# Biases as a matrix row, a moved table load, reordered projections and spectral steps, and VectorE on both halves of two border units

## The chip, the cores and the metric

One Trainium2 chip; the same program runs on its 8 cores, each on one image of a batch of 8. The time of a run is that of the slowest core, in device microseconds (us). Below, PE is TensorE, DVE is VectorE, ACT is ScalarE, POOL is GpSimd and SP is SyncE, which issues most of the DMAs.

## The reference

Four layers follow one another on an image of 16 x 16 tokens of 192 channels, all in float32.

```
L0: x += proj(attention(LN(x)));  x += W2 gelu(W1 LN(x) + b1) + b2
    # 12 heads of 16, windows of 14 x 14 (the image is padded to 28 x 28, so 4 windows),
    # relative positions added to the scores, softmax over 196 keys
L1: x += hid @ W2 + b2,  hid = h * sigmoid(1.702 h),  h = LN(x) @ W1 + b1      # 12 hidden
L2: s = rfft2(x)                                # 16 x 9 complex modes
    o1 = relu(s * w1 + b1)                      # complex product in 8 blocks of 24 channels
    o2 = softshrink(o1 * w2 + b2, 0.01)
    x += irfft2(o2)
L3: as L0, with other weights
```

## The kernel before

A core holds its image in SBUF as two tiles of 128 tokens (`x_res`). There is no scheduler: each engine has its program written out by hand, in order, and waits on semaphores. `attention_block` writes L0 and L3, `bottleneck` L1 and `fourier` L2; each gives one function per engine, and the blocks at the end call them in turn.

**The attention.** Its front makes queries and keys, relative positions and values (`front_pe`, `front_act`, `front_dve`). ACT has one table of functions at a time; `load_table` loads the next one by a tiny activation. Then come 16 *units* (8 *pairs*, `PAIRS`), each with the scores of two attention heads' halves or of border windows. Units 8, 9, 12 and 13 are the border units (`BORDERS`). A unit goes through these steps: PE makes its scores (L541, L558), DVE takes the maxima (L780), ACT the exponentials (L952), PE turns the probabilities over (`transposes`, L578) into the PSUM bank `PT[u]`, ACT or DVE saves them to `probsT` (`save_pt`, L376), and PE multiplies them with the values (L604, L619, L633). `PT` has two banks, 4 for even and 6 for odd units, so the transposes of unit u wait until unit u-2 is saved. Border units are divided by their row sums before they are turned: DVE inverts the sums (L790) and multiplies the half t = 0, POOL the half t = 1 (L785), and the transposes wait for both (`border_ready`).

**After it.** DVE scales the outputs into `oT` (L830, L838), PE makes four projections (L642: tile t from quad n), DVE adds each tile to `x_res` (L883), takes the norm's moments (L222, L224) and normalises (L248); PE fills its wait with dummy products (`keep_warm`, L191) and the MLP follows (L710, L703).

**The spectral layer.** `mix` (L1096 to L1099) is a complex product for channel half c. ACT adds the biases of both layers from a [96, 1] operand, one activation each for real and imaginary part (L1153, L1159); DVE does the soft shrinkage as a clip (L1167) and a subtraction (L1170); PE turns the result (L1134), DVE saves it (L1173), PE goes back to the image (L1141). Between the halves PE makes the part of L1 that is added to the image (L1068) and dummy products.

**The DMAs.** SP issues all loads of L0 in one row, the biases of the values (`along`, L1216) after relative positions, values' weights and key constants. POOL copies `along` into the padded values (L397), and ACT saves the border windows' values behind it (L943), between the exponentials of units 3 and 4.

## Time and profile before

| | |
|---|---|
| median of 3 runs | 122.88 us |
| the profiled execution's own time | 123.14 us |
| its span on the slowest core, core 2 | 121.3 us |
| spans of all cores | 120.3 to 121.3 us |
| PE busy, core 2 | 111.9 us (92%) |
| ACT busy | 74.8 us (62%) |
| DVE busy | 64.8 us (53%) |
| POOL busy | 38.5 us (32%) |

The span runs from the first to the last instruction of one core; 1.84 us of the execution's time lie outside it. Busy shares are means over stages with different limits, so each edit has to be read at its own place in the chain of waits.

### The profile page before, as it was taken

What the parts mean: (1) busy time and instruction counts of PE and PEld (TensorE: products, weight loads), DVE (VectorE), ACT (ScalarE), POOL (GpSimd) and SP (SyncE); (2) the same over time, 40 slices, a digit from 0 to 9 for tenths busy, and PEclk for the clock granted to TensorE, in tenths of its full rate; (3) what the DMA queues carried; (4) which work ended last, traced back from release to release, by engine and by line L of the source; (5) the groups of instructions that cost most, each with busy time, mean ns of one, the idle gap of its engine ahead of it and who ended that gap; (6) DMA issues with size and microseconds to landing.
All of it is one profiled execution on the core that took longest, in us unless ns stands there. A gap on an engine that the chain in (4) does not pass through costs nothing.

```text
span 121.3 us, 3376 instructions; the slowest of 8 cores (120.3 to 121.3 us)
## 1 busy us (share of the span) xinstructions
PE 111.9 (92%) x1310; PEld 90.5 (75%) x1310; DVE 64.8 (53%) x181; ACT 74.8 (62%) x235; POOL 38.5 (32%) x103
## 2 busy tenths in 40 slices
PE   6988999689999989999899988999999999989991
PEld 6987987466677869985567978889666676868980
DVE  5843377768783760055303473437778976491011
ACT  4258386999895374362546027829999976547330
POOL 8599804107231079016700002570104351000000
DMA  4529349800059900229500000000000000000002
GB/s 100 114 38 178 90 80 216 190 6 0 5 92 247 198 30 24 39 33 280 151 0 0 5 0 0 0 0 5 3 0 5 0 5 0 8 0 0 0 0 65
DMA packets 6677, 6.70 MB, mean 55 GB/s; under 512 B 707, under 2 KB 5956, under 8 KB 6662
## 3 DMA queue, kind: packets, MB, share of 16 engines
q1 hardware_dynamic: 6470, 6.37, 24.0%
q8 instruction: 10, 0.16, 0.6%
q10 hardware_dynamic: 192, 0.12, 0.4%
q14 instruction: 5, 0.04, 0.1%
HBM read 6.29 MB, written 0.20 MB: 53 GB/s over the span
## 4 chain that ended last, share of the span: by engine, by line
PE 57%; ACT 12%; DVE 10%; DMA 7%; SPq 6%; issue 4%; POOL 1%; ACTq 0%; POOLq 0%
PE ps L710 9%; PE ps L578 7%; DMA vectors_along_channels<-in_along 7%; SPq L196 6%; PE ps L703 6%; ACT probs L952 5%; PE ps L541 5%; PE ps L604 4%; PE ps L512 3%; PE ps L558 2%; DVE L_ln_stats L222 2%; PE ps L642 2%; ACT xnT L265 2%; DVE x_n L248 2%; PE ps L1096 2%
## 5 line engine op out<-in xcount | busy, mean ns | idle before, releaser
L952 ACT ACTIVATE probs<-ps,neg_max 112x196 f32<-112x196 f32 (+1 forms) x64 | 26.6, 453 | 0.5 <-DVE neg_max L780 0.5
L780 DVE TENSOR_REDUCE neg_max<-ps 112x2 f32<-112x392 f32 (+1 forms) x32 | 16.7, 560 | 4.8 <-PE ps L541 3.3
L578 PE MATMUL ps<-constants_and_vectors,probs 112*98 112x112 f32 (+1 forms) x128 | 16.9, 268 | 1.2 <-ACT probsT L376 1.1
L578 PEld LDWEIGHTS ps<-constants_and_vectors,probs 112*98 112x98 f32 (+1 forms) x128 | 12.1, 127 | 5.8 <-issue 4.2
L952 ACT ACTIVATION_READ_ACCUMULATOR probs<-ps,neg_max 112x1 f32 (+1 forms) x64 | 15.1, 236 | 0.0
L191 PE MATMUL ps<-idle_operand 128*128 128x128 f32 x90 | 13.9, 304 | 1.0 <-DVE idle_operand L1301 1.0
L191 PEld LDWEIGHTS ps<-idle_operand 128*128 128x128 f32 x90 | 12.8, 217 | 1.0 <-DVE idle_operand L1301 1.0
L201 ACT ACT_TABLE_LOAD x9 | 11.5, 1283 | 1.3 <-PEq L1384 1.2
L710 PE MATMUL ps<-xnT,L_w 96*128 96x256 f32 x48 | 11.9, 383 | 0.2
L376 DVE COPY probsT<-ps 98x448 f32<-98x448 f32 (+1 forms) x16 | 10.0, 633 | 2.0 <-PE ps L578 2.0
L541 PE MATMUL ps<-k_pair,q_pair 64*112 64x196 f32 x96 | 10.5, 345 | 0.0
L897 DVE TENSOR_TENSOR x_res<-x_res,ps 128x192 f32<-128x192 f32 x4 | 1.4, 355 | 17.0 <-PE ps L703 17.0
L974 ACT ACTIVATE hT<-ps,constants_and_vectors 128x256 f32<-128x256 f32 x12 | 5.6, 470 | 7.5 <-PE ps L710 7.5
L710 PEld LDWEIGHTS ps<-xnT,L_w 96*128 96x128 f32 x48 | 8.8, 190 | 1.4 <-ACT xnT L265 0.6
L376 ACT COPY probsT<-ps 98x448 f32<-98x448 f32 (+1 forms) x16 | 8.8, 559 | 1.4 <-PE ps L578 1.3
L703 PE MATMUL ps<-L_w,hT 128*128 128x192 f32 x48 | 9.5, 330 | 0.0
L265 ACT ACTIVATE xnT<-ps,constants_and_vectors 96x128 f32<-96x128 f32 x10 | 4.5, 454 | 7.7 <-PE ps L258 7.7
L541 PEld LDWEIGHTS ps<-k_pair,q_pair 64*112 64x112 f32 x96 | 7.4, 172 | 2.4 <-issue 1.5
L785 POOL TENSOR_SCALAR probs<-probs,border_inv 128x196 f32<-128x196 f32 x8 | 7.2, 902 | 6.3 <-DVE border_inv L790 6.0
L703 PEld LDWEIGHTS ps<-L_w,hT 128*128 128x128 f32 x48 | 8.2, 190 | 0.8 <-ACT hT L974 0.4
L229 ACT ACTIVATE L_ln_std<-L_ln_moments,epsilon 128x1 f32<-128x1 f32 x8 | 2.2, 292 | 9.8 <-DVE L_ln_moments L224 9.8
L388 POOL COPY k_pair<-constants_and_vectors 32x1176 f32<-32x1176 f32 (+1 forms) x8 | 7.3, 914 | 2.3 <-DVE x_n L248 1.9
(121 smaller groups left out, 190.3 us busy)
## 6 DMA issues: line engine op xcount, KB each, us to landing
L_w<-in_L_conv_mlp_w SPq DMA_DIRECT2D x4, 576.0 KB, 8.0
k_pair<-in_key_onehot SPq DMA_DIRECT2D x6, 98.0 KB, 3.0
L_w_qkv<-in_L_qkv SPq DMA_DIRECT2D x2, 192.0 KB
L_w_proj<-in_L_proj SPq DMA_DIRECT2D x2, 192.0 KB, 5.7
L_rel_pos<-in_L_rel_pos SPq DMA_DIRECT2D x15, 24.5 KB, 2.1
L_w_qkv<-in_L_qkv SPq DMA_DIRECT2D x2, 144.0 KB, 3.4
vectors_along_channels<-in_along SPq DMA_DIRECT2D x1, 288.0 KB, 4.5
dft<-in_dft SPq DMA_DIRECT2D x1, 288.0 KB, 5.4
```

Of the source, the lines that this page charges most:

```text
L191: nc.tensor.matmul(ps[:, bank, 0:128], idle[:, :], idle[:, :], start=True, stop=True)
L196: queue.dma_start(dst, src).then_inc(done, 16)
L201: nc.scalar.activation(unused[:, n:n + 1], epsilon[:, 0:1], function)
L376: copy(probsT[:, u, 0:cols], PT[u][:, 0:cols]).then_inc(pt_saved[by_vector(u)], 1)
L388: nc.gpsimd.tensor_copy(k_pair[rows, slots, 1:WINDOWS, :].rearrange("c s w k -> c s (w k)"), k_bias[rows, 0:n].rearrange("c (s o) -> c s o ...
L541: mm = nc.tensor.matmul(S[bank][0:QHALF, t, :], q_pair[rows, par, slot, QHALF * t:QHALF * t + QHALF], k_pair[rows, slot, 0, :], start=True ...
L578: mm = nc.tensor.transpose(PT[u][:, at:at + q], probs[0:q, u % RING, t, HALF * k:HALF * k + HALF], start[0:q, 0:q])
L703: return nc.tensor.matmul(ps[:, Y_BANKS[t], 0:C], hT[:, f, 128 * t:128 * t + 128], w2[:, f, :], start=f == 0, stop=f == FT - 1)
L710: mm = nc.tensor.matmul(ps[:, H_BANKS[f % 3], 0:TOK], w1[:, k, 128 * f:128 * f + 128], xnT[0:CH, k, :], start=k == 0, stop=k == 1)
L780: nc.vector.tensor_reduce(neg_max[0:rows, u % RING, :], S[s_bank(u)][0:rows, :, :], AXX, ALU.max, negate=True).then_inc(max_done, 1)
L785: op(probs[:, u % RING, t, :], probs[:, u % RING, t, :], border_inv[:, u % RING, t:t + 1], None, ALU.mult).then_inc(border_ready[t], 1)
L952: ex = nc.scalar.activation(probs[0:rows, u % RING, t, :], S[s_bank(u)][0:rows, t, :], ACT.Exp, bias=neg_max[0:rows, u % RING, t:t + 1], a ...
```

## The change

Seven edits:

1. The last unit (15) is turned into PSUM bank 2, and its transposes no longer wait for unit 13 to be saved.
2. DVE multiplies both halves of the second border unit of each pair (9 and 13); POOL keeps the second half of units 8 and 12 only.
3. The projection of tile 1 from quad 0 comes after the last one of tile 0.
4. In L0's front the load of the exponential's table comes after the first masked queries and no longer ahead of the queries' copies.
5. The biases of L2 become row 96 of its weights. The two inputs get a row 96 too, which holds one in the real part and zero in the imaginary part (`bias_rows_pool`). ACT's first activation becomes one `Relu` over both parts, its second goes away, and DVE clips and subtracts from PSUM. The row of biases has a DMA of its own, and the constants lose 8 columns.
6. In L2, L1's image products come after the first half's transposes and no longer ahead of them.
7. There, one dummy product follows the second mix, and the three between the halves go.

```diff
-            PT = [ps[0:HALF, (4, 6)[u % 2], :] for u in range(UNITS)]
+            PT = [ps[0:HALF, (4, 6)[u % 2] if u < UNITS - 1 else 2, :] for u in range(UNITS)]
...
-                    for done in border_ready:
-                        pe.wait_ge(done, BORDERS.index(u) + 1)
+                    at = BORDERS.index(u)
+                    pe.wait_ge(border_ready[0], (1, 3, 4, 6)[at])
+                    pe.wait_ge(border_ready[1], at // 2 + 1)
...
-                if u >= 2:
+                if 2 <= u < UNITS - 1:
                     pe.wait_ge(pt_saved[by_vector(u - 2)], saves(u - 2, by_vector(u - 2)))
...
                 projection(pe, 0, 0)
-                pe.wait_ge(corner_saved, 1)
-                projection(pe, 1, 0)
 
             def mlp_pe(pe):
                 pe.wait_ge(o_saved, OUTS)
                 projection(pe, 0, 1).then_inc(proj_done, 1)
+                pe.wait_ge(corner_saved, 1)
+                projection(pe, 1, 0)
...
-                normalise_border(nc.vector.tensor_scalar, dve, u, 0)
+                normalise_border(nc.vector.tensor_scalar, dve, u, 0, border_ready[0])
+                if BORDERS.index(u) % 2:
+                    normalise_border(nc.vector.tensor_scalar, dve, u, 1, border_ready[0])
...
-                for u in BORDERS:
-                    normalise_border(nc.gpsimd.tensor_scalar, pool, u, 1)
+                for u in BORDERS[::2]:
+                    normalise_border(nc.gpsimd.tensor_scalar, pool, u, 1, border_ready[1])
...
+            def bias_rows_pool(pool):
+
+                for n, tile in enumerate((spec, spec1)):
+                    for part in range(2):
+                        if n or part:
+                            pool.wait_ge(rows_set, 2 * n + part)
+                        nc.gpsimd.memset(tile[CH:CH + 1, :, part * MODES:(part + 1) * MODES], 1.0 - part
+                                         ).then_inc(rows_set, 1)
...
                 for c in range(2):
                     act.wait_ge(m1, c + 1)
-                    for t in range(2):
-                        nc.scalar.activation(spec1[:, c, t * MODES:(t + 1) * MODES],
-                                             ps[0:CH, M1_BANKS[c], t * MODES:(t + 1) * MODES], ACT.Relu,
-                                             bias=fb[:, 0, c, t:t + 1]).then_inc(r1, 1)
-                for c in range(2):
-                    act.wait_ge(m2, c + 1)
-                    for t in range(2):
-                        nc.scalar.activation(spec2[:, c, t * MODES:(t + 1) * MODES],
-                                             ps[0:CH, M2_BANKS[c], t * MODES:(t + 1) * MODES], ACT.Identity,
-                                             bias=fb[:, 1, c, t:t + 1]).then_inc(r2, 1)
+                    nc.scalar.activation(spec1[0:CH, c, :], ps[0:CH, M1_BANKS[c], 0:2 * MODES], ACT.Relu).then_inc(r1, 1)
...
-                    dve.wait_ge(r2, 2 * c + 2)
-                    nc.vector.tensor_scalar(clip[:, c, :], spec2[:, c, :], -SHRINK, SHRINK, ALU.max, ALU.min
+                    dve.wait_ge(m2, c + 1)
+                    nc.vector.tensor_scalar(clip[:, c, :], ps[0:CH, M2_BANKS[c], 0:2 * MODES], -SHRINK, SHRINK, ALU.max, ALU.min
                                             ).then_inc(cl, 1)
                     dve.wait_ge(cl, c + 1)
-                    nc.vector.tensor_tensor(spec2[:, c, :], spec2[:, c, :], clip[:, c, :], ALU.subtract).then_inc(shr, 1)
+                    nc.vector.tensor_tensor(spec2[:, c, :], ps[0:CH, M2_BANKS[c], 0:2 * MODES], clip[:, c, :], ALU.subtract).then_inc(shr, 1)
...
                 pool.wait_ge(ones_by_pool_set, 2)
+                pool.wait_ge(rel_zeroed[0], 1)
+                pool.wait_ge(A0["rel_pos_zeroed"], 2)
+                F["bias_rows_pool"](pool)
+                pool.wait_ge(F["rows_set"], 4)
                 A0["N1"].wait_normalised(pool, TILES - 1)
```

Three orders change with it. On ACT in L0's front, before (`unused` is the target of the table's tiny activation, L201):

```order
L201 ACT_TABLE_LOAD
L201 ACTIVATE unused<-epsilon 128x1
L919 COPY qT<-ps 128x16x16 x2
L744 ACTIVATE q_pair<-qT,constants_and_vectors 128x256
L924 COPY kT<-ps 128x256
L928 COPY rel_by_token_rows<-ps 128x32x14
L744 ACTIVATE q_pair<-qT,constants_and_vectors 128x256 x3
L932 COPY v_win<-ps 98x12x2x16
```

and after:

```order
L921 COPY qT<-ps 128x16x16 x2
L745 ACTIVATE q_pair<-qT,constants_and_vectors 128x256
L926 COPY kT<-ps 128x256
L930 COPY rel_by_token_rows<-ps 128x32x14
L745 ACTIVATE q_pair<-qT,constants_and_vectors 128x256 x3
L201 ACT_TABLE_LOAD
L201 ACTIVATE unused<-epsilon 128x1
L936 COPY v_win<-ps 98x12x2x16
```

The load stands behind the masked queries (L745) now, directly ahead of the copy of the values. On PE at the end of L0's attention, before, with what each row waits for:

```order
L604 MATMUL ps<-probsT,v_win 32x14x14 x7
L642 MATMUL ps<-L0_w_proj,oT 128x192 [waits L0_outputs_saved,L0_projection_loaded]
L642 MATMUL ps<-L0_w_proj,oT 128x192 [waits L0_corner_outputs_saved]
L642 MATMUL ps<-L0_w_proj,oT 128x192 [waits L0_outputs_saved]
L642 MATMUL ps<-L0_w_proj,oT 128x192 [waits L0_corner_outputs_saved,L0_outputs_saved]
L191 MATMUL ps<-idle_operand 128x128 x7
```

and after:

```order
L605 MATMUL ps<-probsT,v_win 32x14x14 x7
L643 MATMUL ps<-L0_w_proj,oT 128x192 [waits L0_outputs_saved,L0_projection_loaded]
L643 MATMUL ps<-L0_w_proj,oT 128x192 [waits L0_outputs_saved]
L643 MATMUL ps<-L0_w_proj,oT 128x192 [waits L0_corner_outputs_saved]
L643 MATMUL ps<-L0_w_proj,oT 128x192 [waits L0_corner_outputs_saved,L0_outputs_saved]
L191 MATMUL ps<-idle_operand 128x128 x7
```

The projection that finishes tile 0 is the third before and the second now; L3 has the same rows. On PE at the end of L2, before:

```order
L1099 MATMUL ps<-mixed_1,L2_weights 96x144
L1068 MATMUL ps<-L1_weights,L1_hid_T 128x192 [waits L1_hid_T_saved,L2_spectrum_saved]
L1068 MATMUL ps<-L1_weights,L1_hid_T 128x192 [waits L1_hid_T_saved]
L1134 MATMUL ps<-constants_and_vectors,mixed_2 96x96 [waits L2_shrunk]
L1134 MATMUL ps<-constants_and_vectors,mixed_2 96x96 x2
L191 MATMUL ps<-idle_operand 128x128 x3
L1134 MATMUL ps<-constants_and_vectors,mixed_2 96x96 [waits L2_shrunk]
L1134 MATMUL ps<-constants_and_vectors,mixed_2 96x96 x2
L191 MATMUL ps<-idle_operand 128x128 x2
```

and after:

```order
L1104 MATMUL ps<-mixed_1,L2_weights 96x144
L191 MATMUL ps<-idle_operand 128x128
L1147 MATMUL ps<-constants_and_vectors,mixed_2 96x96 [waits L2_shrunk]
L1147 MATMUL ps<-constants_and_vectors,mixed_2 96x96 x2
L1072 MATMUL ps<-L1_weights,L1_hid_T 128x192 [waits L1_hid_T_saved] x2
L1147 MATMUL ps<-constants_and_vectors,mixed_2 96x96 [waits L2_shrunk]
L1147 MATMUL ps<-constants_and_vectors,mixed_2 96x96 x2
L191 MATMUL ps<-idle_operand 128x128 x2
```

The image products (L1068, now L1072) stand between the two halves' transposes, and one dummy product is left ahead of them.

## Rows read from the trace of the kernel before

**Rows 1.** Span and granted TensorE clock of the slowest core.
```profile
core 2: 121.3 us, clock 1.000
```

**Rows 2.** Chain that ended last, core 2, first block (start us, us, what).
```profile
11.88 7.99 DMA vectors_along_channels<-in_along
```

**Rows 3.** Timeline of ACT, core 2 (start us, us; in brackets idle before and its releaser).
```profile
21.28 0.98 ACT L943 COPY v_win<-ps 28x192 f32<-28x192 f32 x3 [1.01 <-POOL v_win L397]
```

**Rows 4.** Chain, core 7, its front.
```profile
7.76 0.46 ACT xnT L265
...
8.23 1.28 ACT L201
...
10.41 1.74 PE ps L475 x64
```

**Rows 5.** Chain, core 2, the same place of the second block.
```profile
74.51 0.40 ACT xnT L265
...
76.69 1.74 PE ps L475 x63
```

**Rows 6.** Timeline of ACT, core 7 (start us, us, instructions; idle before and releaser).
```profile
15.45 0.48 ACT L932 COPY v_win<-ps 98x384 f32<-98x384 f32 x1 [2.27 <-PE ps L485]
```

**Rows 7.** Timeline of POOL, core 7, ahead of the keys' fill.
```profile
3.86 0.42 POOL L1241 MEMSET v_win<- 98x384 f32 x1
5.71 3.84 POOL L388 COPY k_pair<-constants_and_vectors 32x1176 f32<-32x1176 f32 x4 [1.43 <-DVE x_n L248]
```

**Rows 8.** Timeline of SP, core 7: the relative positions' issues.
```profile
3.42 4.36 SPq L196 DMA_DIRECT2D L_rel_pos<-in_L_rel_pos  x7
```

**Rows 9.** DMA issues: KB each, median us from issue to landing.
```profile
L_rel_pos<-in_L_rel_pos SPq DMA_DIRECT2D x15, 24.5 KB, 2.1
```

**Rows 10.** Timeline of PE, core 2: the last unit's transposes, and the dummies before the second norm.
```profile
101.74 0.56 PE L578 MATMUL ps<-constants_and_vectors,probs 112*98 112x112 f32 x4 [0.24 <-ACT probsT L376]
...
105.70 1.73 PE L191 MATMUL ps<-idle_operand 128*128 128x128 f32 x14
```

**Rows 11.** Timeline of DVE, core 2, second block, border units.
```profile
94.07 0.32 DVE L785 TENSOR_SCALAR probs<-probs,border_inv 128x196 f32<-128x196 f32 x1
94.30 0.56 DVE L780 TENSOR_REDUCE neg_max<-ps 112x2 f32<-112x392 f32 x1
94.78 0.61 DVE L376 COPY probsT<-ps 98x448 f32<-98x448 f32 x1
...
99.58 1.21 DVE L376 COPY probsT<-ps 98x448 f32<-98x448 f32 x2
```

**Rows 12.** Chain, core 2, end of the second block's attention.
```profile
95.54 0.62 PE ps L578 x4
...
104.36 1.19 PE ps L642 x6
```

**Rows 13.** The tile oT, core 2, first block: durations ns min/median/max, first and last start.
```profile
L838 DVE TENSOR_TENSOR oT<-ps,inverse_image x2: 280/286/291, 39.2 to 39.5; 128x128 f32<-128x128 f32 x2
```

**Rows 14.** Chain, core 2, end of the spectral layer.
```profile
65.87 0.84 PE ps L1068 x4
...
67.09 0.70 PE ps L191 x6
67.79 0.26 PE ps L1134 x3
```

**Rows 15.** Groups of the spectral stretch (busy us, mean ns; idle before).
```profile
L1173 DVE COPY spectrum_T<-ps 96x288 f32<-96x288 f32 x2 | 0.9, 450 | 0.3 <-PE ps L1134 0.3
...
L1167 DVE TENSOR_SCALAR clipped<-mixed 96x288 f32<-96x288 f32 x2 | 0.6, 306 | 5.1 <-ACT mixed L1159 5.1
```

**Rows 16.** Timeline of SP, core 2: issue of the spectral weights.
```profile
34.90 2.01 SPq L196 DMA_DIRECT2D L_weights<-in_L_weights  x1
```

**Rows 17.** DMA issues, the same weights.
```profile
L_weights<-in_L_weights SPq DMA_DIRECT2D x1, 288.0 KB, 10.0
```

**Rows 18.** Timeline of PE, core 2, first use of the spectral constants.
```profile
53.57 1.62 PE L1112 MATMUL ps<-dft,x_res 128*96 128x288 f32 x6
```

More of the change, by code:

```diff
@@ L71 @@
 for _name, _n in (("ident", 128), ("vectors", 2 * len(VECTORS)), ("q_masks", 4), ("rel_masks", 2), ("L0_k_b", 2), ("L3_k_b", 2), ("L0_b1", FT), ("L3_b1", FT),
-                  ("L2_biases", 8)):
+                  ):
     START[_name] = (sum(n for _, n in START.values()), _n)
@@ L781, in maxima_dve, with normalise_border @@
                                         negate=True).then_inc(max_done, 1)
-            def normalise_border(op, eng, u, t):
+            def normalise_border(op, eng, u, t, done):
                 eng.wait_ge(border_inv_done, BORDERS.index(u) + 1)
                 op(probs[:, u % RING, t, :], probs[:, u % RING, t, :], border_inv[:, u % RING, t:t + 1], None, ALU.mult
-                   ).then_inc(border_ready[t], 1)
+                   ).then_inc(done, 1)
             def normalise_border_dve(dve, u):
@@ L911, in front_act @@
                     N1.save_act(act, [1])
-                    load_table(ACT.Exp, 1)
                 else:
@@ L930, in front_act @@
                     masked_act(act, n)
+                if first:
+                    load_table(ACT.Exp, 1)
                 act.wait_ge(v_product, 1)
@@ L1077, in fourier @@
             idft = sb("idft", [MH, 3, TOK])
-            fw = sb("L2_weights", [CH, 2, 2, 3, CH])
-            fb = constants("L2_biases", CH).rearrange("p (n c t) -> p n c t", n=2, c=2)
-            spec, spec1, spec2, clip = [sb(n, [CH, 2, 2 * MODES]) for n in ("spectrum", "mixed_1", "mixed_2", "clipped")]
+            fw = sb("L2_weights", [CH + 1, 2, 2, 3, CH])
+            spec, spec1 = sb("spectrum", [CH + 1, 2, 2 * MODES]), sb("mixed_1", [CH + 1, 2, 2 * MODES])
+            spec2, clip = sb("mixed_2", [CH, 2, 2 * MODES]), sb("clipped", [CH, 2, 2 * MODES])
             specT = sb("spectrum_T", [MH, 3, C])
-            loaded, negated = sem("L2_loaded"), sem("L2_negated")
+            loaded, negated, rows_set = sem("L2_loaded"), sem("L2_negated"), sem("L2_bias_rows_set")
             loads = [(dft[:, :, :], a["dft"].rearrange("(t p) m -> p t m", p=128)),
                      (idft[:, :, :], a["idft"].rearrange("(k p) t -> p k t", p=MH)),
-                     (fw[:, :, :, 0:2, :].rearrange("p n c t o -> p (n c) (t o)"), a["L2_weights"])]
+                     (fw[0:CH, :, :, 0:2, :].rearrange("p n c t o -> p (n c) (t o)"), a["L2_weights"][0:CH]),
+                     (fw[CH:CH + 1, :, :, 0:2, :].rearrange("p n c t o -> p (n c) (t o)"), a["L2_weights"][CH:CH + 1])]
             f_mm, f_ev = sem("L2_spectrum"), sem("L2_spectrum_saved")
             m1, r1 = sem("L2_layer1"), sem("L2_layer1_saved")
-            m2, r2 = sem("L2_layer2"), sem("L2_layer2_saved")
+            m2 = sem("L2_layer2")
             cl, shr = sem("L2_clipped"), sem("L2_shrunk")
@@ L1118, in pe_part @@
                     add_to_spectrum(pe, c, ps[0:CH, F_BANKS[c], 0:2 * MODES]).then_inc(f_mm, 1)
+                pe.wait_ge(rows_set, 4)
                 for c in range(2):
@@ L1122, in pe_part @@
                 for c in range(2):
-                    pe.wait_ge(r1, 2 * c + 2)
+                    pe.wait_ge(r1, c + 1)
                     mix(ps[0:CH, M2_BANKS[c], 0:2 * MODES], 1, c, spec1[:, c, :]).then_inc(m2, 1)
+                keep_warm(1, IDLE_BANK)
                 for c in range(2):
-                    if c == 0:
-                        pe.wait_ge(f_ev, 2)
+                    if c == 1:
                         for t in range(TILES):
                             add_to_image(pe, t, ps[:, Y_BANKS[t], 0:C])
-                    else:
-                        keep_warm(3, IDLE_BANK)
                     pe.wait_ge(shr, c + 1)
@@ L1184, in dve_part @@
                         next_norm.normalise_dve(dve, 0)
-            return dict(negate_pool=negate_pool, pe=pe_part, spectrum_of_x=spectrum_of_x, dft=dft, act=act_part, dve=dve_part,
+            return dict(negate_pool=negate_pool, bias_rows_pool=bias_rows_pool, rows_set=rows_set, pe=pe_part, spectrum_of_x=spectrum_of_x, dft=dft, act=act_part, dve=dve_part,
                         weights=(loads, loaded), y_added=y_added)
@@ L1364, in layout @@
     blocks = np.zeros((4, BS, 2, 2, 2, 4, BS), np.float32)
+    biases = np.stack([a[f"L2_conv_b{n}"].reshape(2, CH, 2) for n in (1, 2)]).transpose(0, 1, 3, 2)
     for n in range(2):
@@ L1368, in layout @@
             blocks[b, :, n, :, :, b, :] = w[:, b].transpose(1, 0, 3, 2)
-    shared["L2_weights"] = blocks.reshape(CH, 4, 2 * CH)
-    a["L2_biases"] = np.stack([a[f"L2_conv_b{n}"].reshape(2, CH, 2) for n in (1, 2)]).transpose(2, 0, 1, 3)
+    shared["L2_weights"] = np.concatenate([blocks.reshape(CH, 4, 2 * CH), biases.reshape(1, 4, 2 * CH)])
     a["vectors"] = np.concatenate([pairs(columns[n]) for n in VECTORS], 1)
```

2 lines of the change are left out of this document (1 added, 1 removed).

## The prediction

> **What bounds the kernel now.** I read the spans of all cores first, then the chain of waits, then the timelines around each edit. Core 2 ends last, at 121.3 us and at full granted clock [rows 1], up to 1.0 us behind the others (the table of times), so the clock explains nothing. The difference lies in the first block. On core 2 the biases of the values are issued at 11.88 and land 7.99 us later [rows 2]; POOL copies them, and ACT stands idle for 1.01 us ahead of the border values [rows 3]. On core 7 that idle time is absent. There the front is a chain through ACT: the saved norm, the table load, the queries' copies, PE's relative positions [rows 4]. So two kinds of core must be kept apart: those that wait for a late DMA, and those on which ACT's front counts. From there both run alike, and in both blocks the end of the attention is PE's own row of work with few waits.
>
> **The moved table load (edit 4).** In the chain of core 7 the norm's save ends at 7.76 + 0.46 = 8.22 and PE starts its relative positions at 10.41: 2.19 us, with the load of 1.28 us inside [rows 4]. In L3 the same two steps, without a load between them, take 76.69 - (74.51 + 0.40) = 1.78 us [rows 5]. The difference, 0.41 us, is what the edit can give. The load's new place is ACT's wait for the values' product, 2.27 us of idle time [rows 6]; with its activation it takes about 1.5 us, so it is hidden, and if that cover were gone it would cost up to 1.5. The Trainium skill, page "ScalarE: Activation LUTs", section "What ACT_TABLE_LOAD costs", says that a switch costs about 1.28 us of load and as much again of drain, 2.66 us in all; by that the load would outlast the 2.27 us by 0.39 and give back the gain. The trace speaks against the second half: on core 7 the whole way of 2.19 us holds the load and two copies.
>
> Two things could hold the 0.41 back. POOL gets four small memsets ahead of the keys' fill. The nearest row is a memset of 384 elements in 0.42 us [rows 7]; each new one has 288 and waits for the one before, so I take 0.36, 1.4 in all, against 1.43 us of idle time there [rows 7]. They may run 0 to 0.3 late, as they also wait for the constants; what comes behind them, the windows of x, PE needs only after the 1.74 us of relative positions [rows 4]. And the relative positions must have landed: the last issue ends at 3.42 + 4.36 = 7.78 [rows 8], began some 0.6 before, and a landing takes 2.1 us [rows 9], so about 9.3 to 9.9, ahead of the new start of 10.41 - 0.41 = 10.00. Full gain, then, on cores like 7. On core 2 it is nothing: the DMA's landing stays, ACT only waits longer. Which kind ends last is chance, since the landings scatter from core to core. I take half, **-0.2**, with 0 and -0.41 as ends.
>
> **The last unit's bank and the second border units (edits 1, 2).** At the end of the second block PE idles 0.24 us for unit 13's save [rows 10]. Without that wait unit 15 is turned as soon as PE is through with unit 14, at 101.50: at most -0.24 per block. Against it stands DVE. A half's multiplication starts 94.30 - 94.07 = 0.23 us ahead of its successor [rows 11], so the second half shifts DVE by 0.23 in each of units 9 and 13, and DVE has no idle time behind unit 9's. Its save of unit 7 ended at 94.78 + 0.61 = 95.39 [rows 11] and PE turned unit 9 at 95.54 [rows 12], which waits for that save: shifted, the save ends at 95.62 and PE starts at about 95.67, 0.13 late. That moves all of PE behind it, and the maxima of unit 14 too. Then the saves of units 11 and 12, which end at 99.58 + 1.21 = 100.79 [rows 11], come some 0.37 late, and unit 14's transposes wait for the second of them: 101.16 + 0.05 = 101.21, and 0.56 later, near 101.77, unit 15 can be turned. It was turned at 101.74 [rows 10]. What POOL loses was not late before: its half of unit 9 was ready while PE was still at unit 8. So the bank's gain is spent by DVE: **0.0** per block, with ends -0.24 (DVE's shift hidden) and +0.25 (both shifts seen in full and the bank worth nothing).
>
> **The projections (edit 3).** From the end of the outputs three projections take 1.19 us, 0.40 each, and the first addition follows [rows 12]. Now only two stand there. The second needs the first half of `oT`, which DVE writes in 0.29 us [rows 13], less than the first projection's 0.40: no wait. So the addition comes 0.40 earlier. DVE is the chain from there to the second normalised tile, and tile 1's projections end before DVE comes to them. PE's seven dummy products start behind the last projection, about 0.1 later than 105.70, and take 1.73 [rows 10]; they now end near 107.6, 0.1 to 0.2 after the first normalised tile is there. That costs the first tile's transposes some tenths but the second tile's, which set the end, almost nothing: I take -0.36 per block, ends -0.40 and -0.20. Two blocks: **-0.72**.
>
> **The spectral layer (edits 5 to 7).** PE is the chain here without a break. Behind the last mix stand the image products, 0.84 us, transposes, three dummies, 0.70, and transposes, 0.26 [rows 14]. The image products stay in the sum, only their place changes. The dummies fall from three to one, 0.70 x 2/3 = **-0.46** if nobody else becomes late. ACT's second activation is gone, and it was not in PE's way before; the `Relu` in one piece needs 0.4 us where PE gives it about 1. DVE now reads PSUM. A clip from SBUF takes 0.306 us; a copy of the same shape from PSUM, the nearest row, 0.450 [rows 15]. I take 0.45 for the clip and 0.45 for the subtraction. The first half is mixed about 1 us before the second, so its shrinkage ends at the end of the second mix, 65.87, where PE still has a dummy. The second ends at 65.87 + 0.04 + 0.45 + 0.03 + 0.45 = 66.84. PE comes to it after dummy, transposes and image products: 65.87 + 0.23 + 0.26 + 0.84 = 67.20. So 0.36 us of cover remain; a clip twice as slow from PSUM would use it up and more by 0.1. The Trainium skill, page "VectorE: DVE Perf Modes", section "Why PSUM operands drop a tier", says that a float32 operand in PSUM holds a single-source operation at one element per cycle; that speaks against reading PSUM twice, and the trace agrees with the direction (0.450 against 0.306), but the price stays under the cover. Ends: -0.58 and -0.30.
>
> The row of biases adds one DMA issue, some 0.6 us of SP by the mean of the seven [rows 8], at 34.90 + 2.01 = 36.91 [rows 16], ahead of L3's weights, which nobody needs before this layer is over: hidden. PE and POOL now wait for four landings. The weights' own took 10.0 us [rows 17], and PE's first wait for them ends at 53.57 [rows 18].
>
> **The sum.** 0.2 + 0.0 + 0.72 + 0.46 = 1.38 us off. On the profiled execution, 123.14 with core 2 last, only 1.18 would show: 121.96. The median of the runs, 122.88, lies 0.26 below that execution. 122.88 - 1.38 = **121.5 us**.
>
> **The rivals.**
>
> *The bank pays and the front counts* (chance 0.14). DVE's shift by 0.23 finds slack, so each block gains 0.24, and the front gives 0.41: 122.88 - 0.41 - 0.48 - 0.72 - 0.46 = 120.8. For it: the margins at unit 9 are 0.1 us, within what a timeline can tell. Against: DVE's row shows no idle time there.
>
> *DVE becomes the bound around the border units* (0.18). Both blocks lose 0.25 and a late landing holds the front: 122.88 + 0.50 - 0.72 - 0.46 = 122.2. For it: the saves of units 7, 11 and 12 all stand behind the added multiplications. Against: it needs the bank to give nothing at all.
>
> *The load's drain takes the front's gain* (0.03, the page's rule above): the copy of the values and all behind it come 0.39 late, 122.88 - 1.18 = 121.7.
>
> *The row of biases comes late, and the kernel is slower than before* (0.03). Its packet stands behind 288 KB and ahead of L3's weights, and PE's spectrum of x at 53.57 waits for it. It decides from 53.57 + 1.4 = 55.0 on, 18 us after its issue: if it took 20 us, twice the longest landing here, it would come at 56.9 and give 122.88 + 3.3 - 1.4 = 124.8. Against: that landing is at most 10.0 us.
>
> *The edits do more than I can see* (0.04), some of each other's waits vanish: below 120.4.
>
> **How the numbers follow.** My forecast, 121.1 to 122.0, has 0.58. A difference of 2%, 2.46 us, is about what a measurement of this kernel can tell from no change, and all cases but the last two lie within it. The range reaches from the first rival to just beyond the second: 120.7 to 122.3. Faster by over 2%: 0.05; slower by over 2%: 0.02.
>
> **What the profile after would show.** Front: on most cores PE starts the relative positions 1.8 us after the norm's save, and the table load lies in ACT's wait for the values. Border: unit 9 is turned about 0.1 later behind scores, and unit 15 follows unit 14 without a wait for ACT, at no earlier time after the scores. Projections: the first addition 0.8 us after the outputs where it was 1.2. Spectral: from the last mix to the saved second half 0.46 less, no wait of PE for the shrinkage. I am wrong if PE waits at L1147 for DVE, if the dummies hold up both tiles' transposes, or if unit 15's turn comes clearly earlier or later than I have it.

## The result, and the profile after

| | runs | median us | median core's span |
|---|---|---|---|
| kernel before | 20 | 122.93 | 120.7 (in its later runs) |
| changed kernel | 20 | 122.43 (122.0 to 123.7) | 120.0 |

The ratio is 0.9961, 95% interval 0.9947 to 0.9976: 0.5 us faster, where 1.4 were forecast and the range ended at 122.3. Medians in the tables are over all executions, but for three of one kernel below in which a whole die was slow, while the ratios and their intervals use the fast ones alone, those within 1.5% of their kernel's fastest. The profiled execution took 122.0 us; core 1 ends last, but only 0.6 us behind the first.

```profile
core 1: 120.2 us, clock 1.000
```

**The front**, ACT of core 1 in the timeline (start us, us; idle before and its releaser in brackets), and then PE:

```profile
8.56 0.45 ACT L265 ACTIVATE xnT<-ps,constants_and_vectors 96x128 f32<-96x128 f32 x1 [1.47 <-PE ps L258]
...
13.58 1.28 ACT L201 ACT_TABLE_LOAD   x1
14.88 0.20 ACT L201 ACTIVATE unused<-epsilon 128x1 f32<-128x1 f32 x1
15.83 0.48 ACT L936 COPY v_win<-ps 98x384 f32<-98x384 f32 x1 [0.75 <-PE ps L485]
```
```profile
10.79 0.45 PE L475 MATMUL ps<-L_rel_pos,qT 128*32 128x112 f32 x9
```

From the start of the norm's save to the relative positions (`L_rel_pos`) it is 10.79 - 8.56 = 2.23 us, against 10.41 - 7.76 = 2.65 in [rows 4]: 0.42 gained. The load and its activation end 0.75 before ACT is needed again.

**The border units**, second block. DVE first, then PE:

```profile
92.83 0.55 DVE L786 TENSOR_SCALAR probs<-probs,border_inv 128x196 f32<-128x196 f32 x2
...
93.30 0.56 DVE L781 TENSOR_REDUCE neg_max<-ps 112x2 f32<-112x392 f32 x1
...
93.78 0.61 DVE L376 COPY probsT<-ps 98x448 f32<-98x448 f32 x1
```
```profile
94.54 0.61 PE L579 MATMUL ps<-constants_and_vectors,probs 128*98 128x128 f32 x4 [0.25 <-DVE probsT L376]
...
99.57 1.54 PE L579 MATMUL ps<-constants_and_vectors,probs 128*98 128x128 f32 x12 [0.17 <-DVE probsT L376]
101.04 0.68 PE L634 MATMUL ps<-probsT,v_win 98*32 98x4 f32 x48
```

The two halves delay the next maxima by 93.30 - 92.83 = 0.47 instead of 0.23 [rows 11]. PE waits for DVE's save ahead of unit 9 (the row at 94.54), and again ahead of unit 13 (the row at 99.57). On the other hand units 13, 14 and 15 are now turned in one go of 12 products.

**The projections**: PE's row starts at 103.25, and DVE adds the first tile at 104.35. The row of products hides a wait of 0.18 us for DVE's `oT`, which the rows of PE's weight loads show:

```profile
103.24 0.30 PEld L643 LDWEIGHTS ps<-L_w_proj,oT 128*128 128x128 f32 x2 [0.31 <-issue]
103.72 0.95 PEld L643 LDWEIGHTS ps<-L_w_proj,oT 128*128 128x128 f32 x6 [0.18 <-DVE oT L841]
```
```profile
103.37 0.49 DVE L841 TENSOR_TENSOR oT<-ps,inverse_image 128x128 f32<-128x128 f32 x2 [1.25 <-PE ps L605]
...
104.35 0.35 DVE L886 TENSOR_TENSOR x_res<-x_res,ps 128x192 f32<-128x192 f32 x1 [0.28 <-PE ps L643]
```

**The spectral layer**, PE ahead of the first mix, then DVE and PE at the end:

```profile
59.64 1.18 PE L1067 MATMUL ps<-L_hid_spectrum,L_weights 13*96 13x288 f32 x4 [0.31 <-DVE L_hid_spectrum L1061]
60.96 0.70 PE L1101 MATMUL ps<-spectrum,L_weights 97*96 97x288 f32 x2
```
```profile
65.11 0.45 DVE L1171 TENSOR_SCALAR clipped<-ps 96x288 f32<-96x288 f32 x1
65.60 0.45 DVE L1174 TENSOR_TENSOR mixed<-ps,clipped 96x288 f32<-96x288 f32 x1
...
66.85 0.45 DVE L1177 COPY spectrum_T<-ps 96x288 f32<-96x288 f32 x1 [0.43 <-PE ps L1147]
```
```profile
65.52 0.91 PE L1072 MATMUL ps<-L_weights,L_hid_T 13*128 13x192 f32 x4
66.36 0.45 PE L1147 MATMUL ps<-constants_and_vectors,mixed 96*96 96x96 f32 x3
```

The second shrinkage is done at 66.05, and PE turns that half at 66.36, straight behind the image products (L1072): no wait. But the pause ahead of the first mix has grown: 59.64 + 1.18 = 60.82, and 0.14 later the mix begins. Before, it was 0.05:

```profile
60.50 1.18 PE L1063 MATMUL ps<-L_hid_spectrum,L_weights 13*96 13x288 f32 x4 [0.31 <-DVE L_hid_spectrum L1057]
61.73 0.73 PE L1096 MATMUL ps<-spectrum,L_weights 96*96 96x288 f32 x2
```

The stretches between fixed points of PE's row hardly differ from core to core (mostly 0.02 us), so they can be added up. Medians of the eight cores:

| stretch | before | after |
|---|---|---|
| start of the norm's save to relative positions, block 1 | 2.65 | 2.23 |
| first border scores to corner products, each block | 12.47 | 12.51 |
| first projection to first addition, each block | 1.28 | 1.10 |
| PE's spectrum of x to the second block's relative positions | 23.13 | 22.75 |

That is 0.42 - 2 x 0.04 + 2 x 0.18 + 0.38 = 1.08 us on a core. One core of the eight keeps 0.22 less of the front: on core 5 PE waits for the relative positions' landing.

```profile
10.24 0.59 PE L475 MATMUL ps<-L_rel_pos,qT 128*32 128x112 f32 x16 [0.34 <-DMA L_rel_pos<-in_L_rel_pos]
```

Over the 20 runs the median core shows 0.7 of the 1.08, and the run, which waits for the last core, 0.5. In the profiled pair it is less still, because two stretches that no edit was to touch are longer on the median core:

| in the profiled pair, medians of the eight cores | before | after |
|---|---|---|
| start of the program to the start of the norm's save | 7.81 | 8.19 |
| second block's relative positions to its first projection | 27.61 | 27.92 |
| span | 120.5 | 120.1 |

The second line holds 0.04 of the border units, so 1.08 - 0.38 - (0.31 - 0.04) = 0.43 us are left, which is what the spans show.

### The profile page after: what moved, and what is told of

Its sections match the earlier page's. It is cut to its first block, busy times and chain, and to the rows that moved or that the text cites. A ratio compares the mean times of both kernels' runs of the same rounds, so it can differ in the third digit from the quotient of the medians.

```text
span 120.2 us, 3367 instructions; the slowest of 8 cores (119.6 to 120.2 us)
## 1 busy us (share of the span) xinstructions
PE 112.5 (94%) x1306; PEld 90.9 (76%) x1306; DVE 66.1 (55%) x185; ACT 73.5 (61%) x229; POOL 36.4 (30%) x103
## 4 chain that ended last, share of the span: by engine, by line
PE 56%; ACT 20%; DVE 18%; issue 3%; ACTq 0%
ACT probs L956 12%; PE ps L711 9%; PE ps L704 6%; PE ps L191 5%; DVE neg_max L781 4%; PE ps L579 4%; PE ps L459 4%; PE ps L541 3%; PE ps L512 3%; PE ps L475 3%; PE ps L605 3%; ACT xnT L265 3%; PE ps L485 2%; DVE probs L786 2%; PE ps L258 2%
## 5 line engine op out<-in xcount | busy, mean ns | idle before, releaser
L737 DVE SCALAR_TENSOR_TENSOR q_pair<-ps,constants_and_vectors,q_pair 128x256 f32<-128x256 f32 x12 | 5.2, 477 | 4.2 <-PE ps L512 4.2
```

## The experiments

All medians are of the runs, the spans are medians of the cores at full clock; "fallen" counts cores whose mean granted clock was 0.986 or less. The kernel before ran 95 times beside these (medians 122.94 to 122.98, spans 120.7 to 120.8, 1 of 760 cores fallen).

| kernel | runs | median us | ratio [95%] | span | fallen |
|---|---|---|---|---|---|
| changed, the first 20 runs | 20 | 122.43 | 0.9961 [0.9947, 0.9976] | 120.0 | 2 of 160 |
| changed, again | 12 | 123.39 | 1.0000 [0.9973, 1.0028] | 120.1 | 6 of 96 |
| changed, third chip | 12 | 122.85 | 0.9966 [0.9944, 0.9988] | 120.0 | 4 of 96 |
| without edit 2 | 5 | 121.24 | 0.9858 [0.9844, 0.9871] | 119.2 | 1 of 40 |
| without edit 1 | 12 | 123.33 | 1.0022 [1.0007, 1.0037] | 120.8 | 3 of 96 |
| without edit 3 | 12 | 122.67 | 1.0001 [0.9976, 1.0026] | 120.4 | 5 of 96 |
| bias rows set later | 12 | 122.83 | 0.9980 [0.9957, 1.0003] | 120.1 | 4 of 96 |
| without edits 6, 7 | 9 | 122.80 | 0.9983 [0.9958, 1.0007] | 120.6 | 2 of 72 |
| edits 5 to 7 alone | 12 | 123.15 | 1.0011 [0.9984, 1.0039] | 120.7 | 9 of 96 |
| the same, wait moved up | 12 | 122.61 | 0.9983 [0.9966, 0.9999] | 120.5 | 0 of 96 |
| before, one more wait | 6 | 123.76 | 1.0063 [1.0039, 1.0088] | 121.1 | 5 of 48 |
| edit 4 alone | 9 | 122.55 | 0.9991 [0.9968, 1.0015] | 120.5 | 0 of 72 |
| changed, wait moved up | 6 | 122.18 | 0.9940 [0.9925, 0.9954] | 119.9 | 0 of 48 |
| without 2, wait moved, dummy | 6 | 121.21 | 0.9872 [0.9842, 0.9902] | 118.9 | 0 of 48 |
| the same, rows set later | 5 | 121.29 | 0.9851 [0.9835, 0.9868] | 119.0 | 0 of 40 |

"Changed, again" ran on one chip with the kernels without edit 2, without edit 3 and with the bias rows set later; on a second chip those without edit 1, without edits 6 and 7, with edits 5 to 7 alone and the last but one; on a third the same with the wait moved up, the kernel before with one more wait, edit 4 alone and the last; on a fourth the changed kernel ("third chip") with and without the wait moved. Each ratio is to the kernel before on the same chip.

**POOL keeps its halves (edit 2 undone).**

```diff
-                if BORDERS.index(u) % 2:
-                    normalise_border(nc.vector.tensor_scalar, dve, u, 1, border_ready[0])
...
-                for u in BORDERS[::2]:
+                for u in BORDERS:
```

PE's waits in `transposes` follow.

> The changed kernel without edit 2: POOL multiplies the second half of all four border units again. Theory (DVE's added 0.23 us per unit holds PE at unit 9's transposes and again at unit 13's): from the scores of pair 4 to the corner outputs a block takes 12.35 us, 0.2 less than the 12.57 of the changed kernel; PE's waits of 0.25 and 0.17 for the saves by DVE are gone, and the bank's 0.24 shows. The time is 0.4 below the changed kernel's. Rival (the stretch is bound by ACT's exponentials, not by DVE): 12.5 or more, and the time is unchanged.

121.24 us. From border scores to corner products it is 12.05 us on all cores, 0.46 less than in the changed kernel; twice that is the whole 0.9 of the span. PE of core 2 waits ahead of neither unit 9 nor unit 13:

```profile
93.76 1.28 PE L579 MATMUL ps<-constants_and_vectors,probs 128*98 128x128 f32 x8
...
99.23 1.54 PE L579 MATMUL ps<-constants_and_vectors,probs 128*98 128x128 f32 x12
100.70 0.47 PE L634 MATMUL ps<-probsT,v_win 98*32 98x4 f32 x33
```

From unit 8's turn to the next products it is 94.97 - 93.76 = 1.21 here and 95.08 - 93.64 = 1.44 after; from unit 12's turn to the corner products 2.43 here (98.27 to 100.70) and 2.66 after (98.38 to 101.04). So edit 2 costs 0.23 at each of the two border units of a block. The median run is more than 0.9 below the changed kernel's, 1.2 below its first set and 2.15 below the one on this chip; the stretches account for 0.9 of that, and among the rest are the fallen cores, 6 of 96 there and 1 of 40 here.

**The shared bank again (edit 1 undone).**

```diff
-            PT = [ps[0:HALF, (4, 6)[u % 2] if u < UNITS - 1 else 2, :] for u in range(UNITS)]
+            PT = [ps[0:HALF, (4, 6)[u % 2], :] for u in range(UNITS)]
```

> The changed kernel without edit 1: the last unit is turned in a shared bank again, VectorE keeps both halves of the two border units. From the first border scores to the corner products the kernel before takes 12.47 us, the changed one 12.51, the one with edit 1 alone 12.05. Theory A (the two edits add up, the bank is worth 0.42 and VectorE's halves cost 0.46 per block): 12.93 here, cores' spans about 0.85 longer than the changed kernel's 120.1. Theory B (VectorE's shift hides behind the wait that the shared bank causes, so the halves cost nothing without edit 1): 12.5 here and the same span as the changed kernel.

12.91 us for the stretch, 0.40 more than in the changed kernel, as theory A has it; the span is 120.8, 0.7 more, where 0.85 were expected. With edit 1 the two prices are 12.47 - 12.05 = 0.42 gained and 12.51 - 12.05 = 0.46 lost, and they add up.

**The projections back (edit 3 undone).** `projection(pe, 1, 0)` and its wait stand ahead of tile 0's last again.

> The changed kernel without edit 3: the projection of tile 1 from quad 0 is second again. Theory (the order is worth 0.40 less a new wait of about 0.2 for the first half of oT): the first projection to the first addition takes 1.21 us against 1.03, 0.37 more in two blocks. Rival (the edit gave its full 0.40 and 0.2 were lost elsewhere): 1.4.

From the first projection to the first addition it is 1.28 us again, 1.10 with the edit. The median core's span grows by 0.3, by the stretches 2 x 0.18. The run's median of 122.67 shows nothing of it against the scatter of the runs.

**The bias rows set later.** POOL's four memsets and their wait stand behind the border keys.

```diff
-                F["bias_rows_pool"](pool)
-                pool.wait_ge(F["rows_set"], 4)
                 A0["N1"].wait_normalised(pool, TILES - 1)
...
                 A0["border_keys_pool"](pool)
+                F["bias_rows_pool"](pool)
+                pool.wait_ge(F["rows_set"], 4)
```

> The changed kernel with POOL's four memsets of the bias rows behind the border keys of L0, where no normalisation of DVE runs beside them, and no longer ahead of the keys' fill. Theory (the memsets slow DVE's first normalisation): it takes 0.38 us again on all cores, the second starts at 5.15 and not 5.33, POOL's fill at 5.7 and not 6.05 to 6.4, and the time is 0.1 to 0.2 lower. Rival (chance of the start): both as in the changed kernel, the time the same.

DVE's first normalisation takes 0.38 us on all cores; in the changed kernel it took 0.51 to 0.59 on seven of eight. So the place of the memsets is the cause. The second normalisation takes 0.38 in both kernels, though in the changed one it too runs beside a memset:

```profile
4.39 0.72 POOL L1113 MEMSET spectrum<- 1x288 f32 x2
5.17 0.82 POOL L1113 MEMSET mixed<- 1x288 f32 x2
```
```profile
4.67 0.56 DVE L248 TENSOR_SCALAR x_n<-x_res,L_ln_moments,L_ln_rstd 128x192 f32<-128x192 f32 x1
...
5.33 0.38 DVE L248 TENSOR_SCALAR x_n<-x_res,L_ln_moments,L_ln_rstd 128x192 f32<-128x192 f32 x1
```

(These are rows of core 3.) So not every memset slows DVE, and why these do stays open. The spans are the same, 120.1: where PE turns the tile late for a reason of its own (the last section), DVE's 0.2 is hidden.

**The clock in the mixing.** The second set of runs of the changed kernel showed what the first had hardly shown.

> The changed kernel as it is, as the base of this group. Theory: the change gives 0.9 us from the first block's saved norm to the end (front 0.42, projections 0.18 + 0.19, spectral layer 0.44, border units and bank -0.04 each, 0.1 to 0.2 lost at two places), and the start of the program gives about 0.2 of it back, because POOL's four new memsets run beside DVE's first normalisation (L248), which takes 0.51 to 0.59 us on 7 of 8 cores where it took 0.38. Rival: the later start is chance, the dummies at the start running longer at the lower clock; then this run may show normalisations of 0.38 and a mean core span near 119.8. Expected of the ratio to the kernel before: 0.996.

In 6 of 12 runs one core ended 1.4 to 2.4 us after the median core, with a mean clock of 0.986. The profiled run had such a core, core 2. Its windows (the third number from the end is the granted clock, 1.00 is 2.4 GHz, 0.50 is 1.2 GHz):

```profile
60.50:61.50 1.00, 0.91 (x4) 0.32 (x2) 0.00 (x0) 0.45 (x2) 0.00 (x0) 1.00 0.00 0
61.50:62.50 1.00, 0.95 (x6) 0.82 (x7) 0.00 (x0) 0.34 (x1) 0.00 (x0) 1.00 0.00 0
62.50:63.50 1.00, 1.00 (x5) 0.71 (x4) 0.00 (x0) 0.41 (x1) 0.00 (x0) 0.65 0.00 0
63.50:64.50 1.00, 1.00 (x6) 1.00 (x5) 0.00 (x0) 0.00 (x0) 0.00 (x0) 0.50 0.00 0
64.50:65.50 1.00, 1.00 (x4) 0.61 (x4) 0.00 (x0) 0.41 (x1) 0.00 (x0) 0.50 0.00 0
65.50:66.50 1.00, 1.00 (x6) 0.92 (x6) 0.09 (x1) 0.00 (x0) 0.00 (x0) 0.64 0.00 0
```

The first mix began at 61.55, and the clock fell 1.2 us later. PE is busy through the whole fall, and each product takes longer: 0.69 us for a row of two that took 0.41 on the same core just before.

```profile
62.33 0.41 PE L1104 MATMUL ps<-spectrum,L_weights 97*96 97x144 f32 x2
...
63.79 0.69 PE L1104 MATMUL ps<-spectrum,L_weights 97*96 97x144 f32 x2
```

The clock is low for about 2 x (0.35 + 0.50 + 0.50 + 0.36) = 3.4 us, and the stretch takes 24.43 instead of 22.75 us: 1.68 lost. (The expectation below says 3.9 us, which is too much.) The other fallen cores that have a trace (two without edit 3, one of the third chip) fell at the same place, 1.3 to 1.7 us after the first mix began. The four next kernels ask what there lets it fall.

*Edits 5 to 7 alone:*

> The kernel before with edits 5 to 7 alone. On some cores of the changed kernel the granted clock falls from 2.4 to 1.2 GHz in the spectral mixing for 3.9 us and the core loses 1.7 us; in no run of the kernel before does it. Theory A (the bias row lengthens PE's pause ahead of the first mix, 0.14 us where 0.05 was, and that is what tips the clock): it falls here too, on some 5 of 100 cores. Theory B (the fall comes with the attention's edits, which move the spectral layer to another moment or leave PE less to do): no core falls here. Either way the spectral stretch is 0.38 us shorter on the cores at full clock, and the median core ends 0.2 to 0.4 earlier than before.

9 of 96 fell, so the attention's edits are not needed. The stretch is 22.75, as in the changed kernel, but the median core gains nothing. In this profiled run six of eight cores lose some 0.3 in block 2, between the relative positions and the first scores: 5.29 to 5.34 us instead of 5.02.

*Edits 6 and 7 undone in the changed kernel:* the image products stand ahead of the transposes and three dummies between them.

> The changed kernel without edits 6 and 7: image products ahead of the first half's transposes, three dummy products between the halves; the bias row stays. On the cores at full clock 0.4 longer than the changed kernel (the prediction's price of the two dummies, 0.46). The clock falls 0.5 to 1.5 us after the first mix has begun, ahead of the place where dummies were taken out. Theory A (the pause ahead of the first mix tips it): it still falls on some cores. Theory B (the missing dummies do): no core falls.

2 of 72 fell; the stretch takes 23.18 us, 0.43 more. So the dummies taken out are worth 0.43, and the clock falls with them in place too.

*The kernel before with one wait more*, on a semaphore that was reached long before:

```diff
                     add_to_spectrum(pe, c, ps[0:CH, F_BANKS[c], 0:2 * MODES]).then_inc(f_mm, 1)
+                pe.wait_ge(negated, 1)
                 for c in range(2):
                     pe.wait_ge(f_ev, c + 1)
```

> The kernel before with one further, long satisfied wait of PE (on the negated weights) ahead of the first mixing product; nothing else. Theory A (a pause of PE ahead of the first mix of 0.14 us instead of 0.05 is what lets the clock fall): the pause is 0.14, some 5 to 10 of 100 cores fall to 1.2 GHz in the mixing, and the run that ends last is often one of them; other cores lose 0.08. Theory B (it is the new order and the row of biases itself that matter): a pause of 0.14 and no core falls, as in the kernel before.

```profile
60.19 1.18 PE L1063 MATMUL ps<-L_hid_spectrum,L_weights 13*96 13x288 f32 x4 [0.31 <-DVE L_hid_spectrum L1057]
61.51 0.70 PE L1096 MATMUL ps<-spectrum,L_weights 96*96 96x288 f32 x2
```

The pause is 61.51 - 61.37 = 0.14 us, the stretch 0.05 longer, and 5 of 48 cores fell. One wait that never waits makes the kernel 0.8 us slower in the median, ratio 1.0063. The two of its six runs without a fallen core took 123.23 and 123.52 us, so the fall is not the whole of the 0.8.

*Edits 5 to 7 alone with the wait moved up:*

```diff
                 pe.wait_ge(negated, 1)
+                pe.wait_ge(rows_set, 4)
                 for c in range(2):
                     add_to_spectrum(pe, c, ps[0:CH, F_BANKS[c], 0:2 * MODES]).then_inc(f_mm, 1)
-                pe.wait_ge(rows_set, 4)
```

> The spectral edits alone, with PE's wait for the bias rows ahead of the products that end the spectrum, where PE waits anyway. With the wait ahead of the first mix 9 of 96 cores fell. Theory A: the pause is 0.05 again, none or one of some 96 cores falls, the median of the runs is 0.3 to 0.4 us under that of the kernel before. Theory B: the pause is 0.05 and cores fall as often as they did.

```profile
60.20 1.18 PE L1064 MATMUL ps<-L_hid_spectrum,L_weights 13*96 13x288 f32 x4 [0.31 <-DVE L_hid_spectrum L1058]
61.43 0.73 PE L1098 MATMUL ps<-spectrum,L_weights 97*96 97x288 f32 x2
```

The pause is 0.05, and none of 96 fell, against 9 of 96 (on another chip). Over all kernels, 41 of 896 cores fell with a further wait ahead of the first mix, and 1 of 1064 without; on the one chip on which this kernel and the one with the wait added both ran, it is 5 of 48 with and 0 of 392 without. Theory A is shown as to the wait: at this place it lets the clock fall. That it does so by the longer pause is likely, but no run lengthened the pause in another way.

*The changed kernel with that wait moved up, and itself beside it:*

> The changed kernel, only PE's wait for the bias rows moved ahead of the products that end the spectrum. Theory A (the fall of the clock behind that wait takes back much of the change's gain in many runs): no core falls, 0.08 to 0.13 less on each core beside, and the runs' median is 122.1 to 122.3, with a scatter as narrow as that of the kernel before; the changed kernel beside it gives 122.4 to 123.4. Theory B (what is missing from the forecast lies in the stages alone): 122.3 to 122.4 for both.

> The changed kernel itself, on the same chip. Theory A: 4 to 8 of 96 cores fall to 1.2 GHz in the mixing, the median of the runs is at least 0.3 above that with the wait moved. Theory B: within 0.1 of it.

122.18 against 122.85 us on one chip, 0.67 less; the fallen cores were none and 4 of 96. Without the four runs in which a core fell the changed kernel has a median of 122.57, so some 0.3 of the 0.67 is the clock's, and 0.07 is the shorter stretch (22.68). The other 0.3 is the difference between 8 and 6 runs in which no core fell, and is not explained; the two intervals of the ratios overlap a little.

**The table load alone (edit 4 on the kernel before).**

> The kernel before with edit 4 alone. Theory A (the move is worth its 0.42 us on every core whose values don't wait for a landing): from the second tile's saved norm to the relative positions 2.23 us instead of 2.65, the median core ends 0.4 earlier, the runs 0.3 to 0.4. Theory B (the start of the queue or a landing takes it back): less than 0.2 in the runs.

On core 7 the save starts at 7.74 and the relative positions at 9.98, 2.24 us. The median core gains 0.25, the median run 0.4; since 1.0 lies inside the ratio's interval, the run's gain isn't settled. On core 0 of the profiled run it was lost: the first border scores came 15.13 us after the relative positions instead of 13.09, and it ended last with 122.2.

**The best.** Edit 2 undone, the wait moved up, and one dummy product in PE's pause ahead of the spectrum's last products; then the same with the rows set later.

```diff
+                keep_warm(1, M1_BANKS[0])
                 for c in range(2):
                     add_to_spectrum(pe, c, ps[0:CH, F_BANKS[c], 0:2 * MODES]).then_inc(f_mm, 1)
```

> The changed kernel without edit 2, with PE's wait for the bias rows moved ahead of the products that end the first layer's spectrum, and one dummy product in PE's wait of 0.31 us there. Theory A: the pause ahead of the first mix is 0.05 again, each core gains 0.08, and the clock falls on no core; 121.1 us against 121.24 with edit 2 undone alone. Theory B (the wait on the bias rows is not the pause): the pause stays 0.14 and some cores still fall. If the dummy holds up the products behind it, 0.1 to 0.2 is lost.

> The changed kernel without edit 2, bias rows set behind the border keys, PE's wait for them moved up and a dummy product in PE's pause there. The sum of what is known: 119.2 for the median core with edit 2 undone, 0.13 less by the wait moved, 0.1 to 0.2 less at the front as the first normalisation takes 0.38 instead of 0.57 us: about 118.9, and runs of 121.0.

121.21 and 121.29 us, 1.3 to 1.5% less than the kernel before. The wait moved and the dummy shorten the median core by 0.3 against edit 2 undone alone, but not the run (121.24 there, with one fallen core of 40). The 0.1 to 0.2 expected of the later rows didn't come. In both profiled runs one core ends 1.0 to 1.2 behind the next, and its chain goes through the landing of the values' biases:

```profile
core 3: 120.1 us, clock 1.000
```
```profile
12.24 7.96 DMA vectors_along_channels<-in_along
20.32 1.21 POOL v_win L397 x4
```

## Why the prediction was wrong

It gave 1.38 us; the stretches gave 1.08 and the runs 0.5. Two steps failed: the projections, priced at twice their worth because no wait was seen, and the last one, which took the gain summed over the stretches for the run's.

- **Front (forecast -0.2, half of 0.41).** The mechanism was right to 0.01 us: 0.42 on all cores but the one on which the relative positions landed late. The price of half, taken for the chance of a late landing, came near the median core's gain with edit 4 alone, 0.25; that is partly luck, as the start of the program scatters by more than this (below).
- **Bank and border units (forecast 0.0 per block).** The sum was right, +0.04, but both terms were half of what they are. The bank gives 0.42 and not 0.24: I took PE's idle time in brackets [rows 10] for the price. From start to start the eight products and the last four take 102.23 - 100.34 = 1.89 us before, and the twelve 100.70 - 99.23 = 1.47 without edit 2: 0.42 less.

```profile
100.34 1.16 PE L578 MATMUL ps<-constants_and_vectors,probs 128*98 128x128 f32 x8
...
102.23 0.55 PE L633 MATMUL ps<-probsT,v_win 98*32 98x4 f32 x37
```

  DVE's added halves cost 0.46 and not 0.24. I gave unit 9 a slack of 0.1, since its group began 0.15 after DVE's save had ended [rows 11, 12]. After, PE starts at 94.54, again 0.15 behind the save's end at 94.39: it had been waiting for that save before, and no idle time was shown. The rival "the bank pays" had a price of 0.24 per block; had edit 2 been left out it would have been 0.42.
- **Projections (forecast -0.36 per block).** Of the terms of the sum this one failed most: -0.18. "The second needs the first half of `oT`, which DVE writes in 0.29 us, less than the first projection's 0.40: no wait" counted DVE's time from the wrong end. DVE waits for the same outputs as the first projection and begins 0.12 behind it (103.37 and 103.25); its half is done at 103.66, and PE loads the weights of the second projection at 103.72, 0.47 after the first began. Of the 0.40 the wait takes back 0.18; the 0.04 that are left may be that load, which was hidden behind other products before. So the projection that was moved away had filled a wait for half of its time.
- **Spectral layer (forecast -0.46).** The two dummies gave 0.43 and DVE held nobody up, at 0.45 us for each of its two readings of PSUM, as forecast. What I missed was the wait on the bias rows: I counted POOL's memsets and the DMA, but not that PE's new wait stands alone between two products. It costs 0.05 to 0.07 on each core, and it is the place at which the clock of single cores falls.
- **Dummies behind the projections** cost nothing: from the first addition to the turn of its tile it is 2.33 in both.
- **From stretches to cores.** The sum was subtracted from the median of the runs as if each core's gain were the run's. Between the stretches and the median core of the 20 runs 0.38 was lost, by a later start and a longer second block as in the profiled pair. The start is mostly chance: the kernels before with one more wait and with edit 4 alone, which have none of the new memsets, begin the norm's save at 8.17 and 8.06 in the median, hardly before the 8.19 here. The memsets have a part in it: the core that starts first begins it at 7.78 here and at 7.61 in the kernel before, a 0.17 that cores with a late start do not add. In block 2, the first 16 scores take 1.90 us on four cores and 1.58 on the others, and the last outputs start 0.14 late on most; the kernel before shows neither in its profile, other kernels here on some cores. Why is open, and no run was made for it.
- **From cores to runs.** Between the median core and the run another 0.2 was lost. Four things hit single cores: the late start, the late landing that no edit shortens, the halts in block 2 and the clock's fall. In the 20 runs that the forecast is held against the fall counts for next to nothing: two cores fell, and without these two runs the median is 122.41 instead of 122.43. It counts where more cores fell, as in the second set, 6 in 12 runs, with a ratio of 1.0000.

The missing 0.88 divides so: 0.30 between forecast and stretches (projections 0.36, blocks 0.08 and spectral layer 0.08, less 0.22 at the front), 0.38 between stretches and median core, 0.20 between median core and run. Only the 0.30 is shown edit by edit. On the chip where both were run, the changed kernel is 0.12 below the kernel before and 0.79 with the wait moved, where the stretches then give 1.15; what is left fits the start, the landing and the halts, but was not tested by itself.

The range of 120.7 to 122.3 missed by 0.13. None of the rivals had a term for the scatter from core to core or for the clock, and the price of the row of biases was looked for in its DMA and its memsets alone. The rival of a late row of biases was said to lie beyond 2.46 us; by its own sum, 124.8, it lies 1.9 above the kernel before.

## What to carry to other kernels

Price a wait from start to start of what stands around it and not by the idle time beside it: an engine can be bound by a release that its row doesn't show. Put a new wait of PE where PE waits anyway, even if it is always satisfied. Where a run is the last of eight cores, list what delays single cores, and give an edit only the part of its gain that these cores see.

## What the runs showed of the hardware

- The granted clock fell from 2.4 to 1.2 GHz in the midst of dense products, while PE was busy for 1.00 of each microsecond, 1.2 to 1.7 us after two pauses of 0.31 and 0.14 us, in all four traces that have it. With a further wait ahead of the mix it fell on 41 of 896 cores, without on 1 of 1064. The Trainium skill, page "TensorE: Matmul & The Clock Gate", section "A second HAM failure mode: psum-queue depth-cycling", tells of another kernel in which short but frequent idles between groups of products make the clock swing between its two levels. The trace agrees that short idles suffice, 0.31 and 0.14 us here.
- A satisfied wait ahead of the first mix lengthened PE's pause by 0.09 us (0.14 less 0.05), in the changed kernel and in the kernel before.
- The start differs from core to core by how fast the first products run: ten dummies take 2.34 us on core 1 of the changed kernel and 1.45 on core 3, though the granted clock reads 1.00 on both, and the first tile is turned 0.5 later.

```profile
3.76 2.34 PE L191 MATMUL ps<-idle_operand 128*128 128x128 f32 x10
5.89 0.64 PE L258 MATMUL ps<-constants_and_vectors,x_n 128*96 128x128 f32 x2
```
```profile
3.77 1.45 PE L191 MATMUL ps<-idle_operand 128*128 128x128 f32 x10
5.37 0.39 PE L258 MATMUL ps<-constants_and_vectors,x_n 128*96 128x128 f32 x2 [0.16 <-DVE x_n L248]
```

- With four memsets of POOL on one partition, set early, DVE's first normalisation of a 128x192 tile took 0.51 to 0.59 us on seven of eight cores; with them set later it took 0.38 on all. The second one took 0.38 beside such memsets as well.
